# The last network of a four-network graph kernel: ends of tiles one loop step per hand-over, more banks and buffers, tiles in mixed order

### What does this kernel compute?

```python
def _gatv2_head(x, A_shape, w1, w2, a, Wlin):
    x1 = x @ w1
    x2 = x @ w2
    E = jax.nn.leaky_relu(x1[:, None, :] + x2[None, :, :], negative_slope=0.01)
    s = E @ a
    s = jnp.tanh(s / 8.0) * 8.0
    s = jnp.exp(s) * A_shape
    s = s / jnp.sum(s, axis=-1, keepdims=True)
    out = s @ x @ Wlin.T
    return jax.nn.leaky_relu(out, negative_slope=0.01)
heads = [_gatv2_head(x, A_shape, w1[h], w2[h], a[h], Wlin[h]) for h in range(w1.shape[0])]
return jnp.concatenate(heads, axis=-1) @ w
...
h = jnp.maximum(_layernorm(x, axis=-1), 0.0)
x = x + _L3_gnn_ref(h, adj, L3_gnn_w1, L3_gnn_w2, L3_gnn_a, L3_gnn_Wlin, L3_gnn_w)
```

### Which lines change?

The tiles are taken in the order 7, 1, 8, 2, 0, 9, 3, 4, 5, 6, 10; `q` is the place in that order. The end of a tile is spread over more unit steps, one for each hand-over from engine to engine, so that the drain has eight steps, not five. `linear` and `final` have two PSUM banks each, and `linear`'s copies four buffers. TensorE issues `linear` ahead of `final` within a step. ScalarE copies each tile's `PQ` from a bank of its own, where VectorE copied all at the end, and VectorE waits for the own terms of a tile where that tile begins. The first two units have no sums on TensorE. The dense branch is adapted.

```diff
-UNIT = [(T, i * CAPS[T] // n, (i + 1) * CAPS[T] // n) for T in range(NT) for n in [-(-CAPS[T] // GS)] for i in range(n)]
+ORDER = (7, 1, 8, 2, 0, 9, 3, 4, 5, 6, 10)
+UNIT = [(q, T, i * CAPS[T] // n, (i + 1) * CAPS[T] // n)
+        for q, T in enumerate(ORDER) for n in [-(-CAPS[T] // GS)] for i in range(n)]
...
-EVAC, LINEAR, FINAL = 3, 4, 5
-DRAINED = UNITS + FINAL
+EVAC, LINEAR, COPIED, LEAKY, FINAL, HEADS_OUT = 3, 4, 5, 6, 7, 8
+DRAINED = UNITS + HEADS_OUT
...
-    return 1 if size(u) >= 3 else 0
+    return 1 if u >= 2 and size(u) >= 3 else 0
...
+def num_bank(q):
+    return 4 + q % 2
+
+
+def linear_bank(q):
+    return 6 if q % 2 else 3
+
+
+def final_bank(q):
+    return 7 if q % 2 else 1
...
-        LRS = [T2[:, 0:HD], T2[:, HD:2 * HD]]
+        LRS = [T2[:, 0:HD], T2[:, HD:2 * HD], JUNK[:, 0:HD], JUNK[:, HD:2 * HD]]
...
+            for q, T in enumerate(ORDER):
+                act.wait_ge(x1_done, q + 1)
+                nc.scalar.copy(PQ[:, T, :], bank(3 + q % 2, HEADS))
+                nc.scalar.activation(X1H[:, T, :], bank(1 + q % 2), ACT.Copy).then_inc(x1_evac, 1)
...
-                    T = ended(u, LINEAR)
-                    if T is not None:
-                        act.wait_ge(lin_done, T + 1)
-                        if T >= 2:
-                            act.wait_ge(fin_done, T - 1)
-                        nc.scalar.activation(LRS[T % 2], bank(6), ACT.Copy).then_inc(lin_copied, 1)
+                    q = ended(u, COPIED)
+                    if q is not None:
+                        act.wait_ge(lin_done, q + 1)
+                        if q >= 4:
+                            act.wait_ge(fin_done, q - 3)
+                        nc.scalar.activation(LRS[q % 4], bank(linear_bank(q)), ACT.Copy).then_inc(lin_copied, 1)
...
-            dve.wait_ge(x1_done, NT)
-            nc.vector.tensor_copy(PQ[:, :, :].rearrange("p t h -> p (t h)"), PS[:, 0, 64:64 + NT * HEADS])\
-              .then_inc(p_read, 1)
-            dve.wait_ge(p_read, 1)
...
-                dve.wait_ge(x1_evac, NT)
...
+                    if k0 == 0:
+                        dve.wait_ge(x1_evac, q + 1)
...
-                    if ended(u, LINEAR) is not None:
-                        leaky_lin(ended(u, LINEAR))
-                    if ended(u, FINAL) is not None:
-                        add_heads(ended(u, FINAL), inverse[ended(u, FINAL)])
+                    if ended(u, LEAKY) is not None:
+                        leaky_lin(ended(u, LEAKY))
+                    if ended(u, HEADS_OUT) is not None:
+                        add_heads(ended(u, HEADS_OUT), inverse[ended(u, HEADS_OUT)])
...
-                def linear(T):
-                    pe.wait_ge(numT_evac, T + 1)
-                    if T >= 1:
-                        pe.wait_ge(lin_copied, T)
+                def linear(q):
+                    pe.wait_ge(numT_evac, q + 1)
+                    if q >= 2:
+                        pe.wait_ge(lin_copied, q - 1)
...
-                def final(T):
-                    pe.wait_ge(lr_ready, T + 1)
-                    if T >= 1:
-                        pe.wait_ge(out_ready, T)
+                def final(q):
+                    pe.wait_ge(lr_ready, q + 1)
+                    if q >= 2:
+                        pe.wait_ge(out_ready, q - 1)
...
+                    if ended(u, LINEAR) is not None:
+                        linear(ended(u, LINEAR))
                     if ended(u, FINAL) is not None:
                         final(ended(u, FINAL))
-                    if ended(u, LINEAR) is not None:
-                        linear(ended(u, LINEAR))
```

More of the change, by code:

```diff
@@ L54 @@
 SLOPE = 0.01
-UNIT = [(T, i * CAPS[T] // n, (i + 1) * CAPS[T] // n) for T in range(NT) for n in [-(-CAPS[T] // GS)] for i in range(n)]
+ORDER = (7, 1, 8, 2, 0, 9, 3, 4, 5, 6, 10)
+UNIT = [(q, T, i * CAPS[T] // n, (i + 1) * CAPS[T] // n)
+        for q, T in enumerate(ORDER) for n in [-(-CAPS[T] // GS)] for i in range(n)]
 UNITS = len(UNIT)
-LAST_UNIT = [max(u for u in range(UNITS) if UNIT[u][0] == T) for T in range(NT)]
-EVAC, LINEAR, FINAL = 3, 4, 5
-DRAINED = UNITS + FINAL
+LAST_UNIT = [max(u for u in range(UNITS) if UNIT[u][0] == q) for q in range(NT)]
+EVAC, LINEAR, COPIED, LEAKY, FINAL, HEADS_OUT = 3, 4, 5, 6, 7, 8
+DRAINED = UNITS + HEADS_OUT
 EPS = 1e-7
@@ L66, in size @@
 def size(u):
-    return UNIT[u][2] - UNIT[u][1]
+    return UNIT[u][3] - UNIT[u][2]
 def slots_before(u):
@@ L774, in end_steps @@
                 def end_steps(u):
-                    T = ended(u, EVAC)
-                    if T is not None:
-                        act.wait_ge(eg_used, slots_before(LAST_UNIT[T] + 1))
-                        if T >= 2:
-                            act.wait_ge(lin_done, T - 1)
-                        nc.scalar.activation(AGT[T % 2], bank(4 + T % 2), ACT.Copy).then_inc(numT_evac, 1)
-                    T = ended(u, LINEAR)
-                    if T is not None:
-                        act.wait_ge(lin_done, T + 1)
-                        if T >= 2:
-                            act.wait_ge(fin_done, T - 1)
-                        nc.scalar.activation(LRS[T % 2], bank(6), ACT.Copy).then_inc(lin_copied, 1)
+                    q = ended(u, EVAC)
+                    if q is not None:
+                        act.wait_ge(eg_used, slots_before(LAST_UNIT[q] + 1))
+                        if q >= 2:
+                            act.wait_ge(lin_done, q - 1)
+                        nc.scalar.activation(AGT[q % 2], bank(num_bank(q)), ACT.Copy).then_inc(numT_evac, 1)
+                    q = ended(u, COPIED)
+                    if q is not None:
+                        act.wait_ge(lin_done, q + 1)
+                        if q >= 4:
+                            act.wait_ge(fin_done, q - 3)
+                        nc.scalar.activation(LRS[q % 4], bank(linear_bank(q)), ACT.Copy).then_inc(lin_copied, 1)
                 def spread(u):
-                    T, k0, k1 = UNIT[u]
+                    q, T, k0, k1 = UNIT[u]
                     act.wait_ge(ew_ready, u + 1)
@@ L823, in _ @@
                     act.wait_ge(x1_done, NT + t + 1)
-                    nc.scalar.activation(X1H[:, t, :], bank(1 + t % 2), ACT.Copy).then_inc(x1_evac, 1)
+                    nc.scalar.copy(PQ[:, t, :], bank(3 + (NT + t) % 2, HEADS))
+                    nc.scalar.activation(X1H[:, t, :], bank(1 + (NT + t) % 2), ACT.Copy).then_inc(x1_evac, 1)
                 with act.Fori(0, NT * (NP // GS)) as n:
@@ L1120, in _ @@
                 row_evacuated(dve, nc.vector.tensor_copy, t)
-            for T in range(NT):
-                dve.wait_ge(hsT_done, T + 1)
-                nc.vector.tensor_copy(HST[:, T * P:(T + 1) * P], PS[:, 6 + T % 2, 0:P]).then_inc(hsT_evac, 1)
-            dve.wait_ge(x1_done, NT)
-            nc.vector.tensor_copy(PQ[:, :, :].rearrange("p t h -> p (t h)"), PS[:, 0, 64:64 + NT * HEADS])\
-              .then_inc(p_read, 1)
-            dve.wait_ge(p_read, 1)
+            for q, T in enumerate(ORDER):
+                dve.wait_ge(hsT_done, q + 1)
+                nc.vector.tensor_copy(HST[:, T * P:(T + 1) * P], PS[:, 6 + q % 2, 0:P]).then_inc(hsT_evac, 1)
             sparse = dve.value_load(flag[0:1, 0:1], min_val=0, max_val=1)
@@ L1137, in weigh, with den_sum @@
                                             ALU.mult).then_inc(ew_ready, 1)
-                def den_sum(T):
-                    dve.wait_ge(ew_ready, LAST_UNIT[T] + 1)
+                def den_sum(q):
+                    T = ORDER[q]
+                    dve.wait_ge(ew_ready, LAST_UNIT[q] + 1)
                     n = link.mark(nc.vector.reduce_sum(DEN[:, T, :],
@@ L1147, in den_sum, with den_inverse, leaky_lin, add_heads @@
                     return n
-                def den_inverse(T, total):
+                def den_inverse(q, total):
                     link.after(total)
[L1151 to L1159, removed]
+                    return link.mark(nc.vector.reciprocal(DEN[:, ORDER[q], :], DEN[:, ORDER[q], :]))
+                def leaky_lin(q):
+                    LR = LRS[q % 4]
+                    dve.wait_ge(lin_copied, q + 1)
+                    nc.vector.scalar_tensor_tensor(LR, LR, SLOPE, LR, ALU.mult, ALU.max).then_inc(lr_ready, 1)
+                def add_heads(q, inverse):
+                    T = ORDER[q]
+                    dve.wait_ge(fin_done, q + 1)
                     link.after(inverse)
                     for h in range(HEADS):
-                        ins = nc.vector.scalar_tensor_tensor(HS[:, T, D:2 * D], PS[:, 7, h * D:(h + 1) * D],
+                        ins = nc.vector.scalar_tensor_tensor(HS[:, T, D:2 * D],
+                                                             PS[:, final_bank(q), h * D:(h + 1) * D],
                                                              DEN[:, T, h:h + 1], HS[:, T, D:2 * D], ALU.mult, ALU.add)
@@ L1380, in _ @@
             pool.wait_ge(hx_written, 16 * 2 * NC)
-            for T in range(NT):
```

(67 more changed lines are left out.)

20 lines of the change are left out of this document (6 added, 14 removed).

### Where does the old version spend its time?

One profiled execution on the slowest core, in us unless ns is written; L12 is line 12 of the kernel. 1 busy time (PEld: TensorE's weight loads), 2 busy tenths in 40 slices (PEclk: granted clock), 3 DMA queues, 4 the chain that ended last, 5 costly groups with the idle time before them and its releaser, 6 DMA issues.

```text
span 597.8 us, 6846 instructions
## 1 busy us (share of the span) xinstructions
PE 490.1 (82%) x2077; PEld 305.7 (51%) x2077; DVE 384.3 (64%) x1253; ACT 246.2 (41%) x693; POOL 188.8 (32%) x205
## 2 busy tenths in 40 slices
PE   3999999999997399249999968856987899898741
PEld 3556555555554398249743348754532345443441
DVE  6899575747475855780158962554349888989531
ACT  4245725344352536321310010102337888867810
POOL 3100000000000502226002237772578885575011
PEclk9999999999999599659999978985999899999985
DMA  7930000000000000000000011215862665571000
GB/s 262 326 96 2 0 0 1 0 0 0 0 0 1 2 1 1 1 0 14 1 1 0 19 42 46 53 50 154 282 198 73 183 192 149 147 194 62 5 14 10
DMA packets 24173, 38.57 MB, mean 65 GB/s; under 512 B 5928, under 2 KB 16803, under 8 KB 24136
## 3 DMA queue, kind: packets, MB, share of 16 engines
q0 software_dynamic: 7568, 21.96, 13.2%
q1 hardware_dynamic: 16568, 16.17, 8.2%
HBM read 35.74 MB, written 6.70 MB: 71 GB/s over the span
## 4 chain that ended last, share of the span: by engine, by line
PE 53%; DVE 18%; ACT 11%; POOL 8%; issue 6%; DMA 3%; POOLq 0%; DVEq 0%; ACTq 0%; SPq 0%
PE PS L337 21%; PE PS L1466 10%; ACT A L797 6%; PE PS L1545 5%; POOL XG L1360 5%; DVE UH L1173 3%; POOL A L1394 2%; DVE UH L1194 2%; PE PS L1546 2%; PE PS L362 2%; DVE XG L1162 2%; PE PS L1598 2%; PE PS L355 2%; PE PS L347 2%; PE PS L1413 2%
## 5 line engine op out<-in xcount | busy, mean ns | idle before, releaser
L337 PE MATMUL PS<-AT,UH 128*128 128x512 f32 (+1 forms) x330 | 131.6, 542 | 0.7 <-DVE AT L528 0.7
L337 PEld LDWEIGHTS PS<-AT,UH 128*128 128x128 f32 x330 | 61.6, 190 | 58.0 <-issue 49.3
L1394 POOL DMA_INDIRECT A<-tab,SM x66 | 79.5, 1205 | 32.3 <-issue 18.6
L797 ACT ACTIVATE A<-ident,AT 128x128 f32<-128x128 f32 x264 | 80.5, 388 | 19.7 <-DVE AT L1134 17.3
L1466 PE MATMUL PS<-XG,AT 128*128 128x129 f32 (+1 forms) x484 | 61.9, 291 | 29.0 <-DVE XG L999 19.7
L1466 PEld LDWEIGHTS PS<-XG,AT 128*128 128x128 f32 x484 | 61.0, 207 | 29.4 <-issue 19.8
L1644 PE MATMUL PS<-A 128*128 128x512 f32 x132 | 65.2, 614 | 9.7 <-ACT A L797 5.9
L1324 POOL TENSOR_TENSOR st<-st,mhalf 128x11 f32<-128x11 f32 (+2 forms) x5 | 7.7, 1544 | 178.4 <-DVE st L880 177.4
L1644 PEld LDWEIGHTS PS<-A 128*128 128x128 f32 x132 | 23.2, 191 | 47.3 <-ACT A L797 24.7
L1173 DVE SCALAR_TENSOR_TENSOR UH<-UH,aB 128x128 f32<-128x128 f32 x196 | 43.3, 284 | 0.0
L383 DVE SCALAR_TENSOR_TENSOR R<-R 128x512 f32<-128x512 f32 (+1 forms) x30 | 18.8, 629 | 35.2 <-ACT R L376 35.2
(11 more groups left out here) (234 smaller groups left out, 829.6 us busy)
## 6 DMA issues: line engine op xcount, KB each, us to landing
A<-in_adj SPq DMA_DIRECT2D x10, 677.0 KB, 10.8
tab<-AT SPq DMA_DIRECT2D x11, 258.0 KB, 3.6
A<-tab,SM POOLq DMA_INDIRECT x66, 4.1
tab<-UH SPq DMA_DIRECT2D x4, 256.0 KB, 2.7
X<-in_x SPq DMA_DIRECT2D x1, 640.0 KB
XG<-tab,I POOLq DMA_INDIRECT x33, 2.5
GW<-in_L_gnn_w SPq DMA_DIRECT2D x2, 256.0 KB, 10.2
tabh<-UH SPq DMA_DIRECT2D x2, 256.0 KB, 2.6
```

The costliest lines, as they stand in the source:

```text
L337: last = nc.tensor.matmul(bank(3 * kind + c, hi - lo), src[:, j, :], AT[:, j, lo:hi], start=(j == 0), stop=(j == NT - 1))
L797: ins = nc.scalar.activation(EG[:, n % NE, h * P:(h + 1) * P], ident[:, :], ACT.Copy, scale=EW[:, T, k, h:h + 1])
L1394: pool.indirect_dma_start(GB[u % NG][:, k - k0, :], None, TAB3[:, :], bass.IndirectOffsetOnAxis(ap=SMU[:, T, NBR + k:NBR + k + 1], axis=0) ...
```

### What were the times without the change?

| what | us |
|---|---|
| median of 3 runs | 598.84 (598.57 to 599.35) |
| the profiled execution | 599.68 |
| its span in the profile | 597.8 |
| TensorE busy in the span | 490.1 (82%) |
| VectorE busy | 384.3 (64%) |
| ScalarE busy | 246.2 (41%) |
| GpSimd busy | 188.8 (32%) |
| first instruction of the unit loop on VectorE, from the start of the span | 443.66 |

### What was expected?

VectorE, with ScalarE close behind, was taken to bound the unit loop and a serial chain the drain, the main term. 598.8 less 13 (drain), 4 (loop) and 1 (start) gave 581 us, range 574 to 589.

### What happened to the run time?

The edit saved 2.7% of the run time.

The kernel became faster: the ratio of the new time to the old is 0.9734, with a 95% interval of 0.971 to 0.9757.

The account below looks back on a forecast made before the run.

Parts of the forecast that it names:

- a drain 13 us shorter: From the last unit's weights to the last heads: about 12.5 us instead of 25.4, giving back 13.
- That the second banks would free the drain: Drain: with two banks TensorE and ScalarE work on the next tile while VectorE adds heads; about 12.5 us.
- a chain at 4.94 us a tile: Old drain: with one bank each for `linear` and `final`, tiles end one behind the other, 4.94 us apart.
- That VectorE bounds the drain after the change, at about 10 us and 2 us of waits: New drain: five times four additions and four leaky steps, about 10 us, plus some 2 us of waits at its start.
- The loop's 8 us of waits for copies, of which 4 were taken: Unit loop: 8 of VectorE's 20.4 us waiting for `linear` copies; an extra step should remove them, 4 taken.
- ScalarE stands on the chain too: Unit loop: the reason given for taking only 4 us of gain where removing the copy waits offered 8.
- The start's 2 us, of which 1 was taken: Start: VectorE begins some 2 us earlier without waiting for all own terms; gathers keep their pace, so 1 taken.
- The rival, that late gathers push the last unit back by 19 us: Mixed order frees the five buffers late, VectorE waits for gathers, last unit some 19 us later: 600 us; slower given 0.03.

### Why was the prediction right, and where its steps were off?

The forecast was 581 us with a range of 574 to 589, and the kernel took 583.0 us, down from 598.8. The sum was a drain 13 us shorter, 4 us from the loop and 1 us from the start; measured are 13.0 us in the drain and 3.5 us for loop and start together. The number of the drain held in part by luck: it was credited to the second banks, which gave a little over half of it.

**The main cause.** At the end of the kernel before, five tiles have yet to pass a serial chain: the product `final`, the next tile's `linear`, its copy on ScalarE, its leaky step on VectorE, and then this tile's heads on VectorE, 4.94 us a tile, of which VectorE waited 2.8 us for the copy. Banks, buffers and finer steps take that apart: put alone into the kernel before, they took it from 598.8 to 588.5 us and the drain (from the last unit's weights to the last heads) from 25.4 to 16.3 us. Taking the tiles in mixed order made most of the rest: with the tiles put back into their own order the new kernel took 587.9 us (585.5 to 589.9) and its drain 16.3 us, against 583.0 and 12.4, while its loop took as long, 117.1 us against 117.2.

**That the second banks would free the drain** was the step that failed in its reason, though its number held (12.5 us forecast, 12.4 measured). With the second banks and the buffers alone the kernel before took 592.4 us and its drain 18.1. They took the heads, 1.50 us, out of the chain, but TensorE still had the next tile's `linear` behind this tile's `final`, which waits for this tile's leaky step; so leaky, `final`, `linear`, copy and the next leaky stayed serial, at 3.47 us a tile. The banks and buffers took 7.3 us from the drain, the steps and the order of issue 1.8, though they leave a sixth tile in it, and the mixed order 3.9, by holding five tiles' heads there and not six, and by cutting VectorE's waits for copies from 3.7 us to 0.8. Inside the 7.3 (no run parts the banks from the buffers) stands something that the forecast didn't see: it read the old drain as a chain at 4.94 us a tile, but at its end TensorE ran at a granted clock of 0.50 (1.2 GHz), `final` took 2.05 us in place of 1.13, and the last tiles cost about 2.0 us more. With banks and buffers alone the clock stayed at 1.00 to the end of the drain.

Each of the three leans on the others: with single banks alone put back the new kernel took 593.1 us, since `final` waited for VectorE with the next unit's sums queued behind it (VectorE waited 9.3 us for these, against 3.1), and with the old steps and order of issue alone put back it took 592.2 us.

For the bank, the Trainium skill's page "PSUM — Partial Sum Buffer", section "PSUM bank collisions raise a hardware error", asks for a semaphore guard by bank where two engines use it, TensorE's writes and another engine's reads among them. The kernel has that guard, and the trace shows its price: with one bank `final` stood 2.30 us until VectorE had read another tile's heads, with its own input ready. `final` overwrites the very columns that are read there, so this run can't tell a wait for the bank from one for the data, and what comes of leaving the guard out, no run here shows.

**That VectorE bounds the drain after the change, at about 10 us and 2 us of waits,** held: VectorE was busy for 10.1 of the drain's 12.4 us.

**The loop's 8 us of waits for copies, of which 4 were taken.** The waits went to zero in the loop. Others came back: 2.4 us more for ScalarE's exp, which the forecast had named in kind (ScalarE stands on the chain too). The largest single one is 2.92 us at the last unit: ScalarE makes twelve diagonals and two copies ahead of its tanh and exp.

**The start's 2 us, of which 1 was taken,** was over-sized. The first unit begins 1.87 us earlier, but at the third unit nothing was left. The forecast left out the first two units' sums, which the change moves from TensorE to VectorE: with that one line put back the new kernel took 581.0 us, 2 us less than with it. Each of the two additions is 0.54 us longer, and GpSimd's gathers are held up behind them: two issues took 2.56 and 3.04 us in place of 1.00, and the third unit's rows landed at 454.84 us, against 452.06 with the line put back. TensorE, idle for 12.4 us, meets them at a granted clock of 0.50, which is the lower level of 1.2 GHz, and needs 3.8 us for four passes that took 2.0 us before the change, at the full level.

But with the line put back, where TensorE had run four passes for each of the first two units and was never idle for more than 2.7 us between them, the same passes still took 3.5 us; there they ended in time. So the 2 us come of late rows and low clock together: with the rows early the slow passes cost nothing, and with passes at the full level the late rows would by an estimate have been in time too (454.84 and 2.0 us make 456.84, where VectorE begins with these sums when the line is put back). That idleness brought the low clock, these two runs don't show. The page "TensorE: Matmul & The Clock Gate" of the Trainium skill, section "Part 1: The HAM clock gate (the "warmup" mystery)", has the low rate as the state of an idle TensorE; the trace agrees, with 0.50 in the stretch 448 to 453 us, in which it ran nothing.

**The rival, that late gathers push the last unit back by 19 us,** didn't come: VectorE's waits for gathered rows are 0.8 us in all, and the last unit's weights come 3.5 us earlier.

### What carries over to other kernels?

Where tiles end in a chain that goes back and forth between engines, count what one tile's end costs in the drain, and look in each engine's program for an instruction that could run but stands behind one that waits for another engine: a second bank without a changed order left 3.5 of 4.9 us a tile, and a changed order without the second bank moved the wait into the loop. Moving work from one engine to another is not free even where the first is the busier: price what the receiving engine's longer instruction blocks, here GpSimd's issues. In a serial chain, look at TensorE's granted clock: its passes took up to 2.05 us in place of 1.13 at the end of the old drain. When a number comes out right, test its parts all the same: here 12.5 us for 12.4 hid three causes in place of one.

### What did the runs show of the hardware?

An indirect DMA that GpSimd issues while VectorE adds two operands from SBUF takes longer: GpSimd's issue ends 0.86 to 0.88 us after VectorE's addition, in all thirteen cases between 441 and 469 us of three kernels (in the kernel before, an issue that began at 455.07 took 2.58 us beside an addition that ended at 456.77; after the change, 3.04 us beside one that ended at 450.21), where an issue takes 1.00 us as a rule. An issue that began before the addition wasn't lengthened (441.17, 1.00 us, with the addition from 441.88), nor was that addition (2.29 us, as the one from 447.92, at whose start no issue was under way). The Trainium skill's page "SBUF — State Buffer", section "SBUF: two separate sides", says that VectorE and GpSimd share a pair of ports that one of them holds for its whole instruction, also where VectorE reads two inputs from SBUF and the GpSimd operation reads SBUF. The gather takes its indices from SBUF, and the traces agree for an issue that begins during the addition. For an addition that begins during an issue no wait shows, so they bear the rule out in one order only.

Gathers whose indices lie out of bounds move almost nothing, 18 and 6 GB/s where full slots move 173 and 156, but each takes GpSimd the same 1.0 us to issue, so an empty slot costs as much GpSimd time as a full one.

TensorE's clock fell to its lower level in two places without a long idle stretch: in the old drain after passes of 2.0 us in each 4.9 us, and in the new kernel with its first sums on TensorE, where the four passes from 452.06 us took 3.5 us in place of 2.0 after gaps of 1.7, 1.7 and 2.6 us.
